# A graph layer and a mixture of experts on one core: a shorter lead for the gathering engine, and another place for PE's turning and projecting

## What was changed

In the second gather POOL now issues a pair only once all but five of the pairs before it are used up (a lead of 6 pairs in place of 16), except in the last ring, which keeps the lead of 16. The number of the last ring comes from a new register value that DVE computes. PE turns the sum of the block before (`turn`) and projects the one before that (`project`) ahead of the closing four tiles of a block, and no longer behind them.

```diff
--- before.py
+++ after.py
@@ -145,6 +145,7 @@
 
         quad_i = sb("quad_i", [1, NW + 1], i32)
         rings_i = sb("rings_i", [1, 1], i32)
+        last_ring_i = sb("last_ring_i", [1, 1], i32)
 
         soon_i = sb("soon_i", [1, 2], i32)
 
@@ -384,6 +385,7 @@
 
 
         PR = GR // 2
+        AHEAD = 6
         hbuf = sb("hbuf", [P, 1 + PR, 2, D], fp32)
         ix = sb("ix", [P, GR], i32)
         marks = sb("marks", [P, 2, GR], fp32)
@@ -460,16 +462,20 @@
 
         def gather_gpsimd(pool):
             pool.wait_ge(tables_ready, FBLK + 1)
-            def body(i):
+            def body(i, ahead):
                 for j in range(PR):
                     if j % (PR // 2) == 0:
                         pool.wait_ge(ix_set, i * 2 + (j // (PR // 2) + 1))
-                    await_turn(pool, used, i, PR, j + 1)
+                    await_turn(pool, used, i, PR, j + 1 + PR - ahead)
                     pool.sem_inc(pool_steps, 1)
                     for k in range(2):
                         pool.indirect_dma_start(hbuf[:, 1 + j, k, :], None, xn_dram,
                                                 bass.IndirectOffsetOnAxis(ap=ix[:, 2 * j + k:2 * j + k + 1], axis=0)).then_inc(xn_gathered[j], 16)
-            ring_turns(pool, body)
+            last = pool.value_load(last_ring_i[0:1, 0:1], min_val=2, max_val=TT // GR - 1)
+            body(0, AHEAD)
+            with pool.Fori(1, last) as i:
+                body(i, AHEAD)
+            body(last, PR)
 
         def gather_vector(dve):
             v = nc.vector
@@ -583,13 +589,13 @@
                     for m in quad(s, q):
                         m.then_inc(used, 1)
 
-                for m in quad(end, q):
-                    pass
-                m.then_inc(closed, 1)
                 if not isinstance(w, int) or w >= 1:
                     turn(w - 1, 1 - q)
                 if not isinstance(w, int) or w >= 2:
                     project(w - 2, q)
+                for m in quad(end, q):
+                    pass
+                m.then_inc(closed, 1)
 
             pe.wait_ge(tables_ready, FBLK + TBLK)
             pe.wait_ge(first_summed, NW)
@@ -1035,6 +1041,7 @@
                     v.scalar_tensor_tensor(rings_i[:], soon_i[:, 1:2], 1.0, rings_i[:], ALU.add, ALU.max)
                     link(v.tensor_scalar(last_i[:], last_i[:], 2, None, ALU.arith_shift_right))
                     v.tensor_scalar(quad_i[:, 1:NW + 1], last_i[:], 2.0, 1.0, ALU.mult, ALU.add)
+                    v.tensor_scalar(last_ring_i[:], rings_i[:], -1.0, None, ALU.add)
 
                 def pairs_of(n, pairs):
                     step = 2 if n >= FIRST_BATCHES else pairs
```

## The program it belongs to

```python
def _L0_gnn_ref(x, W, edge_row, edge_col, edge_val):
    h = jnp.einsum('nd,od->no', x, W)
    msgs = edge_val[:, None] * h[edge_col]
    out = jax.ops.segment_sum(msgs, edge_row, num_segments=N_NODES)
    return out
...
# x: 6250 nodes x 256, float32; 100000 edges; x goes through both layers:
x = x + _L0_gnn_ref(_layernorm(x, axis=-1), L0_gnn_W, src, dst, edge_weight)
x = x + _L0_ffn_ref(_layernorm(x, axis=-1)[None], ...)[0]
```

## The kernel as it stood

| what | us |
|---|---|
| median of 3 runs | 2398.8 |
| lowest and highest | 2397.54, 2410.63 |
| time of the profiled execution | 2405.79 |
| its span from first to last instruction | 2404.0 |
| PE busy | 1508.3 (63%) |
| POOL busy | 1204.3 (50%) |
| DVE busy | 970.1 (40%) |
| ACT busy | 645.8 (27%) |

### Its profile

How to read it: one execution, slowest core, us unless ns; L and a number is a source line. 1 busy time by engine, 2 the same in 40 slices (tenths; PEclk the granted TensorE clock), 3 DMA queues, 4 the chain that set the end, 5 groups by cost and what they waited for, 6 DMA issues and landing times. The chain is left out here.

```text
span 2404.0 us, 33977 instructions
## 1 busy us (share of the span) xinstructions
PE 1508.3 (63%) x7875; PEld 1206.6 (50%) x7876; DVE 970.1 (40%) x2547; ACT 645.8 (27%) x1788; POOL 1204.3 (50%) x1170
## 2 busy tenths in 40 slices
PE   5256977564445565555565546464644799998975
PEld 3245866452334343333343434343433799897864
DVE  7995799472112222222222132121317333332338
ACT  5741266330000110101010100101015344443456
POOL 0045558786655555555555444545552355454434
PEclk9595589686668676877677767677876999999988
DMA  4112212224522222222222222222236222224346
GB/s 154 62 54 82 77 52 66 72 66 142 179 79 72 70 70 70 70 70 70 70 70 70 70 61 65 72 66 74 72 70 190 86 71 77 94 85 159 118 145 229
DMA packets 121466, 215.63 MB, mean 90 GB/s; under 512 B 21001, under 2 KB 82756, under 8 KB 121281
## 3 DMA queue, kind: packets, MB, share of 16 engines
q0 software_dynamic: 52864, 140.45, 19.9%
q1 hardware_dynamic: 53664, 56.14, 7.0%
q10 hardware_dynamic: 14880, 18.35, 2.3%
HBM read 172.32 MB, written 42.54 MB: 89 GB/s over the span
## 5 line engine op out<-in xcount | busy, mean ns | idle before, releaser
L470 POOL DMA_INDIRECT hbuf<-xn_rows,ix x640 | 614.9, 961 | 574.2 <-DVE ix L420 217.8
L549 PE MATMUL bank<-hbuf,picks 128*128 x1640 | 535.1, 477 | 549.8 <-SPq L458 274.4
L549 PEld LDWEIGHTS bank<-hbuf,picks 128*128 128x128 f32 x1640 | 363.6, 237 | 714.1 <-issue 660.4
L491 DVE TENSOR_SCALAR picks<-iota_two,marks 128x256 f32<-128x256 f32 x640 | 239.5, 420 | 920.6 <-remote 616.4
L737 POOL DMA_INDIRECT fbuf<-xn_rows,first_tables x196 | 230.1, 1174 | 130.0 <-PE bank L1261 66.9
L627 ACT ACTIVATE agg<-bank 128x256 f32<-128x256 f32 x49 | 18.8, 385 | 863.3 <-PE bank L549 565.5
L1845 PE MATMUL bank<-rowsT,w_sb 128*128 128x128 f32 x1744 | 216.3, 278 | 19.1 <-issue 19.1
L1845 PEld LDWEIGHTS bank<-rowsT,w_sb 128*128 128x128 f32 x1744 | 212.2, 193 | 31.0 <-issue 26.3
L1855 PE MATMUL bank<-w_sb,hT 128*128 128x256 f32 x872 | 209.2, 382 | 0.9 <-ACT hT L1803 0.6
L1781 POOL DMA_INDIRECT expert_out<-y_sb,to_i x112 | 111.4, 995 | 192.6 <-DVE y_sb L1890 188.0
L1279 PE MATMUL bank<-work 128*128 128x192 bf16 x1568 | 154.8, 254 | 75.2 <-DVE work L1067 57.1
(11 more groups left out here) (293 smaller groups left out, 1729.0 us busy)
## 6 DMA issues: line engine op xcount, KB each, us to landing
w_sb<-in_L_ffn_w_dram ACTq DMA_DIRECT2D x28, 512.0 KB
hbuf<-xn_rows,ix POOLq DMA_INDIRECT x640
first_sums<-x SPq DMA_DIRECT2D x49, 128.0 KB
first_sums_back<-first_sums SPq DMA_DIRECT2D x7, 896.0 KB
xn_rows<-xn SPq DMA_DIRECT2D x7, 896.0 KB, 4.6
x<-in_x_dram SPq DMA_DIRECT2D x6, 896.0 KB
ya<-expert_out SPq DMA_DIRECT2D x5, 896.0 KB, 5.3
yb<-expert_out SPq DMA_DIRECT2D x5, 896.0 KB, 7.2
```

Source lines behind the costliest of these rows:

```text
L470: pool.indirect_dma_start(hbuf[:, 1 + j, k, :], None, xn_dram, bass.IndirectOffsetOnAxis(ap=ix[:, 2 * j + k:2 * j + k + 1], axis=0)).then_ ...
L491: s = v.tensor_scalar(picks[:, j % 2, k, :], iota_two[:], marks[:, 0, 2 * j + k:2 * j + k + 1], marks[:, 1, 2 * j + k:2 * j + k + 1], ALU. ...
L549: m = nc.tensor.matmul(bk[q][:, 0:D], picks[:, j, k, q * P:(q + 1) * P], hbuf[:, ds(place + j, 1), k, :].rearrange("p s d -> p (s d)"), st ...
```

## Measured

New time over old: 0.9178, so faster.

| | before | after |
|---|---|---|
| median, us | 2404.72 (4 runs) | 2208.23 (4 runs) |
| ratio, with its 95% interval | | 0.9178 (0.9128 to 0.9227) |
| span of the profiled execution | 2404.0 | 2206.9 |
| second gather: first to last gather issued | 625.3 to 1801.8 | 622.9 to 1603.7 |
| POOL idle ahead of these gathers | 574.2 | 377.3 |

The change saved 196.5 us, and the forecast was 204 us. The gain lies in the second gather, which fell from 1176.5 to 980.8 us in the profiled executions; what stands ahead of it is 2.4 us shorter, and what stands behind it 1.0 us longer.

The account below looks back on a forecast made before the run. The prediction took POOL as the second gather's slowest stage, 806 us plus waits falling from 382 to about 180 us, a gain of some 200 us, with PE's order largely hidden: 2195 us, range 2070 to 2370 us.

Parts of the forecast that it names:

- nothing but alternation costs time: Second gather: neither POOL (806 us of issuing in 1189 us) nor PE (535.1 us of matmuls) bounds the stage alone.
- POOL is the slowest stage: Second gather, after the change: POOL stays slowest, at 806 us of issuing plus its remaining waits.
- a shorter lead shortens the halts: Second gather: POOL stops within 6 pairs of PE's halt, mostly at once; halts last 3 to 5 us, not 10 to 15.
- POOL's waits fall from 382 to about 180 us: Second gather: POOL's waits for new indices or freed slots fall from 382 to about 180 us, gaining some 200 us.
- the halts hold up the engines' instructions: Second gather: POOL's burst holds up what other engines need to go on, probably their instructions, for as long as it lasts.
- PE's new order gives 25 us at most: Second gather: turning and projecting during DVE's picks saves perhaps 0.5 us per block over 49 blocks, largely hidden behind POOL.
- The way to the other side: Second gather: a shorter lead doesn't shorten halts, 40 half rings lose about 2 us more each, about 2480 us; slower: 0.15.

## Afterwards

### Why the prediction was right, and the two steps of it that were wrong

The prediction was 2195 us, within 2070 to 2370 us; the change measured 2208.23 us against 2404.72, a ratio of 0.918.

**The main cause.** POOL gathers a pair of tiles in 2.52 us, and about once a block it runs into a halt: PE's signals to DVE, ACT and POOL stay out, after the change nearly always until POOL has stopped gathering (46 of 48 halts), before it in 37 of 63. Before the change POOL stopped at the end of a half ring of indices, 8 pairs, and could go on only when DVE had refilled them, which DVE does when PE has worked off the lead down to 6 pairs. So POOL lay idle for the halt's end and for the catching up as well: 32 of the 33 pauses over 6 us in that trace ended 1.0 to 1.1 us behind a refill, and the median pause over 1 us was 9.4 us. With a lead of 6 pairs POOL stops at the count of used pairs, and the refill is always there in time; that count comes at the halt's end, and the median pause is 3.2 us. One pause over 6 us still ends behind a refill, 11.8 us in the last ring, which kept the lead of 16. POOL's waits fell from 382 to 185 us, which is the 196.5 us of the result. This was shown by putting the old lead of 16 pairs back and letting POOL copy its own indices: 0.917 of before, where the same lead with DVE's refill had 0.990, with POOL 14 or 15 pairs ahead at the end of each pause. With a lead of 6 and POOL's own indices it was 0.916, so the two cures take away the same loss. The long lead as such costs nothing; what costs is that POOL's next indices hang on how far PE has come.

**That nothing but alternation costs time, and that POOL is the slowest stage** (806 us of issuing, 382 us of waits): right. The busy times of POOL's gathers and PE's matmuls moved by 1% at most. In the kernel after, the stage is 806 us and 54 pauses over 1.5 us, one a block and a few more.

**That a shorter lead shortens the halts from 10 to 15 us to 3 to 5 us, since POOL stops at once:** wrong. DVE's halts (waits of over 5 us) had a mean of 10.4 us before and 10.1 us after. POOL didn't stop at once: its lead carried it 5 gathers, some 7 us, into a halt, and the halt ended 2 to 3 us behind the last of them. With a lead of 3 pairs POOL began only 2 gathers in a halt, the halts fell to 5.9 us, and the update of the semaphore behind a projection, which the change has 8.6 us behind the modelled end of its matmul, to 3.0 us, and yet the kernel took 0.939 of before, longer than with 6. The length of a halt is not what the time hangs on; POOL's pause behind it is.

**That POOL's waits fall from 382 to about 180 us:** they fell to 185 us, but this is in good part luck. The prediction gave no working for the 180 us, and the one mechanism that it named, shorter halts, didn't happen. What it gave the halts, 3 to 5 us, is about what POOL's pause at a halt came to, 3.2 us, which it had not forecast by itself. It named the wait for new indices in passing and gave it no part in the gain, though that wait was the loss.

**That the halts hold up the engines' instructions:** not borne out. Here the two instruction queues together moved 6 packets between 640 and 1750 us in the trace of before, beside dozens of halts. The Trainium skill, Runtime: NRT & Kernel Launch, section "Instruction fetch mechanics", says that a taken branch out of the window of loaded instructions forces a fetch by DMA, which would be a halt of this sort; the trace has too few such packets for it. What comes late is PE's signal: its semaphore's update stands up to about 15 us behind the modelled end of the matmul. The Trainium skill, Perfetto Trace Analysis, section "Tensor Engine Instruction (MATMUL, LD_WEIGHTS)", puts the semaphore's update behind PSUM's acknowledgement and calls the profiler's end of a matmul an estimate; the trace agrees that the two are different events. Whether the matmuls ended late or only their signals did, the trace doesn't say, and no run settled it.

**That PE's new order gives 25 us at most, largely hidden:** right. Alone it gained 21 us (ratio 0.990). Beside the shorter lead no gain of it can be told: 0.921 without it, 0.918 with it, the intervals overlapping.

**The way to the other side** (halts that a shorter lead doesn't shorten, so that POOL can't gather through them, 2480 us): its first half came true and its second didn't follow. POOL still issued 5 gathers in a halt, and its pause behind them fell to 3.2 us. The lead of 16 pairs gave it no more, as the kernel with that lead and POOL's own indices took 0.917 of before and the change 0.918.

### What to carry to other kernels

A buffer's depth isn't the lead it gives: look for the second thing that the producer must be handed (here the half ring of indices), and from how far behind it is refilled: the ring of 16 pairs let the lead fall back to 6 before each half ring. When an engine stops, read what ended the stop in the trace, not how long the others' stops were; two cures that end the same wait don't add up. Of the leads tried, 3 pairs was too short (0.939 of before), and 16 with the refill out of the way (0.917) gave no more than 6 (0.918). A halt came about once a block, every 6 to 8 pairs; that the lead has to cover the pairs between two halts is my reading, and leads between 3 and 6 weren't run.

### What the runs showed of the hardware

While POOL issued indirect gathers without a break (one each 1.26 us), signals of PE reached the others up to about 15 us late. In the kernel after, they mostly came together 2 to 3 us after POOL's last gather; in the kernel before, 26 of 63 halts ended while POOL was still gathering, so a stop of POOL isn't the only thing that ends one. ACT's signals in the same stage were on time (0.01 us). In the kernel after, 158 of PE's 1966 register instructions in this stage took over 0.5 us, 0.70 us in the median, where the others took 0.05 us; on DVE, ACT and POOL none did, and with a lead of 3 pairs 20 of PE's did. The lateness is the same at 21 GB/s as at 85 GB/s, so it goes with the issuing, or with the number of rows and landings, and not with the bytes. These two weren't told apart, and what starts a halt stays open too: in the kernel after, 43 of 48 began within 1.5 us of a point near the block's end where PE loads two values from SBUF and branches, and no run took these away.
